# Sandwich layer on eight cores: inverse deviation of the last two output tiles on ScalarE and VectorE, and the last-but-one residual sum on GpSimd

**Trace summary.** One profiled execution on the slowest core, in us unless ns is written; L12 is line 12 of the kernel. 1 busy time (PEld: TensorE's weight loads), 2 busy tenths in 40 slices (PEclk: granted clock), 3 DMA queues, 4 the chain that ended last, 5 costly groups with the idle time before them and its releaser, 6 DMA issues.

```text
span 665.8 us, 15842 instructions; the slowest of 8 cores (658.6 to 665.8 us)
## 1 busy us (share of the span) xinstructions
PE 589.6 (89%) x4498; PEld 315.6 (47%) x4584; DVE 516.7 (78%) x1070; ACT 495.2 (74%) x961; POOL 303.8 (46%) x333
## 2 busy tenths in 40 slices
PE   0868999899998999999999999998798999999993
PEld 0434455455565555455565555544443444444441
DVE  3573498999999998998998998996636949767244
ACT  1214689889999999899899899888983485854722
POOL 2564021522522523834844743551216799777013
PEclk9988999999999999999999999999999999999998
DMA  7999998999989989998999996899998536742404
GB/s 155 152 188 164 150 193 127 166 197 169 168 176 173 167 162 190 212 148 165 179 189 160 202 166 141 155 170 308 240 251 236 159 109 227 188 159 86 146 23 158
DMA packets 215412, 114.37 MB, mean 172 GB/s; under 512 B 194080, under 2 KB 197408, under 8 KB 214944
## 3 DMA queue, kind: packets, MB, share of 16 engines
q1 hardware_dynamic: 210208, 98.67, 69.6%
q0 software_dynamic: 5120, 14.68, 15.3%
HBM read 62.99 MB, written 23.59 MB: 130 GB/s over the span
## 4 chain that ended last, share of the span: by engine, by line
PE 40%; ACT 17%; issue 14%; SPq 7%; DMA 7%; DVE 5%; ACTq 3%; POOL 2%; POOLq 2%; DVEq 2%
PE PS L638 16%; ACT Pn L1116 10%; PE PS L829 6%; PE PS L844 5%; DMA wbig<-wqkv 5%; SPq L529 4%; PE PS L815 4%; PE PS L697 4%; ACTq L1099 3%; PE PS L714 2%; DVE sneg L878 2%; SPq L601 2%; PE PS L631 1%; DMA xb<-x_ext 1%; POOLq L1254 1%
## 5 line engine op out<-in xcount | busy, mean ns | idle before, releaser
L878 DVE CUSTOM_DVE_ANT_0 sneg<-PS,mqs 128x640 f32<-128x640 f32 (+1 forms) x272 | 213.7, 811 | 31.2 <-PE PS L697 28.8
L1116 ACT ACTIVATE Pn<-sneg,nm 128x640 bf16<-128x640 f32 (+1 forms) x272 | 220.9, 814 | 22.5 <-DVE nm L878 22.5
L638 PE MATMUL PS<-wbig,xll 128*128 128x512 bf16 x737 | 177.6, 379 | 7.3 <-ACT qEO L1186 1.9
L1290 POOL TENSOR_TENSOR kqnat<-tmpAB 128x512 bf16<-128x512 f32 x74 | 94.5, 1280 | 84.8 <-DVE tmpAB L859 78.3
L638 PEld LDWEIGHTS PS<-wbig,xll 128*128 128x128 bf16 x768 | 69.7, 97 | 86.4 <-issue 13.2
L697 PE MATMUL PS<-kT,qEO 128*128 128x128 bf16 (+3 forms) x637 | 106.3, 272 | 1.2 <-DVE nm L878 0.2
L1260 POOL TENSOR_SCALAR st<-st 128x1 f32<-128x1 f32 x44 | 13.2, 301 | 167.2 <-ACT st L1100 161.5
L714 PE MATMUL PS<-v_nat,PT 128*128 128x64 bf16 x1344 | 61.3, 193 | 16.6 <-DVE nm L878 11.0
L714 PEld LDWEIGHTS PS<-v_nat,PT 128*128 128x128 bf16 x1344 | 53.6, 98 | 35.9 <-issue 21.1
L697 PEld LDWEIGHTS PS<-kT,qEO 128*128 128x128 bf16 x656 | 50.7, 98 | 25.4 <-issue 1.4
L856 DVE TENSOR_TENSOR tmpAB<-PS,sb_tabs 128x512 f32<-128x512 f32 x74 | 50.7, 685 | 15.2 <-PE PS L651 9.8
(11 more groups left out here) (106 smaller groups left out, 943.5 us busy)
## 6 DMA issues: line engine op xcount, KB each, us to landing
xb<-x_ext SPq DMA_DIRECT2D x20, 512.0 KB, 6.2
x2spill<-xb SPq DMA_DIRECT2D x17, 512.0 KB, 5.2
wbig<-wqkv POOLq DMA_DIRECT2D x12, 512.0 KB, 24.8
wbig<-wff SPq DMA_DIRECT2D x12, 512.0 KB, 6.2
kT<-x2spill SPq DMA_DIRECT2D x9, 512.0 KB, 5.6
out<-kT SPq DMA_DIRECT2D x9, 512.0 KB, 2.8
tmpAB<-x2spill SPq DMA_DIRECT2D x7, 512.0 KB, 5.5
v_nat<-x2spill SPq DMA_DIRECT2D x7, 512.0 KB, 5.7
```

The lines of the kernel that those rows point to most:

```text
L638: last = pe.matmul(PSf[:, col:col + 512], xlt_part(t, c * 128, 128), wslice(base, c, lo, 512), start=(c == 0), stop=(c == 7))
L878: ve.tensor_tensor_reduce(out=sneg[:, dst + lo:dst + 640], in0=PSf[:, col + lo:col + 640], in1=mqs[:, mcol + lo:mcol + 640], scale=-0.125, ...
L1116: sc.activation(Pn[:, dst + lo:dst + 640], sneg[:, src + lo:src + 640], AF.Exp, bias=nm[:, hc:hc + 1], scale=-1.0, accum_out=rs[:, hc:hc + ...
L1290: gp.tensor_tensor(dst[:, (i % 2) * 512:(i % 2) * 512 + 512], tmpA[:, toff:toff + 512], tmpB[:, toff:toff + 512], ALU.add).then_inc(S["nat ...
```

**Timings so far.**

| what | before |
|---|---|
| median of 3 runs (lowest, highest) | 665.6 us (665.02, 666.32) |
| profiled execution, its own time | 667.43 us |
| its span on the slowest core | 665.8 us |
| spans of the 8 cores | 658.6 to 665.8 us |
| busy PE, DVE, ACT, POOL, share of the span | 89%, 78%, 74%, 46% |
| mean granted clock of the 8 cores | 0.985 to 0.991 |

**Computes.**

```python
def ffn(x, W_r, W_k, W_v, mu_r, mu_k):
    x_prev = concat([zeros, x[:, :-1, :]], axis=1)
    xr = mu_r * x + (1.0 - mu_r) * x_prev
    xk = mu_k * x + (1.0 - mu_k) * x_prev
    r = sigmoid(einsum('btc,dc->btd', xr, W_r))
    k_act = square(relu(einsum('btc,dc->btd', xk, W_k)))
    return r * einsum('btc,dc->btd', k_act, W_v)

def _layernorm(x, eps=1e-5):
    return (x - mean(x)) / sqrt(var(x) + eps)

# attn: 16 heads of 64, rotary positions, causal window of 512
x = x + _layernorm(attn(_layernorm(x), w_qkv, w_out))
x = x + _layernorm(ffn(_layernorm(x), W_r, W_k, W_v, mu_r, mu_k))
```

**Change tried.** For tiles 14 and 15 ScalarE takes the square root of variance plus epsilon, and VectorE takes its reciprocal and the scaled mean. ScalarE evaluates one square root of a constant behind the last sigmoid. The residual sum of tile 14 goes from VectorE to GpSimd. The slots stay as they are.

```diff
 def written(eng, g):
     if g == 15:
         eng.wait_ge(S["obl"], 1)
-    elif g == 13:
-        eng.wait_ge(S["obp"], 1)
+    elif g >= 13:
+        eng.wait_ge(S["obp"], g - 12)
     else:
-        eng.wait_ge(S["ob"], g + 1 if g < 13 else g)
+        eng.wait_ge(S["ob"], g + 1)
...
 def vector_program(ve):
...
                     g = tile_at(n, "ob")
-                    if g is not None and g not in (13, 15):
+                    if g is not None and g < 13:
                         outputs(ve, g)
                     g = tile_at(n, "nb4")
-                    if g == 15:
-                        ve.wait_ge(S["rstd4"], g + 1)
+                    if g in (14, 15):
+                        ve.wait_ge(S["rstd5"], g - 13)
+                        ve.reciprocal(stat2(st4, g, 14, 1), stat2(st4, g, 14, 1))
+                        ve.drain()
                         ve.scalar_tensor_tensor(stat2(st4, g, 15, 1), stat2(st4, g, 12, 1), -1.0, stat2(st4, g, 14, 1),
                                                 ALU.mult, ALU.mult).then_inc(S["nbv"], 1)
+                    if g == 15:
                         left = ffb[:, (g % 2) * 1024:(g % 2) * 1024 + SPLIT]
...
 def scalar_program(sc):
...
                     u = tile_at(n, "fr")
                     if u is not None:
                         sig_out(sc, u)
+                    if u == 31:
+                        sc.activation(spare[:, 0:1], CE, AF.Sqrt, bias=CE, scale=1.0)
+                    g = tile_at(n, "rstd4")
+                    if g in (14, 15):
+                        sc.wait_ge(S["mv4"], g + 1)
+                        sc.activation(stat2(st4, g, 14, 1), stat2(st4, g, 13, 1), AF.Sqrt, bias=CE,
+                                      scale=1.0).then_inc(S["rstd5"], 1)
...
                     g = tile_at(n, "t2")
...
-                        if g == 15:
-                            sc.wait_ge(S["nbv"], 1)
+                        if g >= 14:
+                            sc.wait_ge(S["nbv"], g - 13)
                         else:
                             sc.wait_ge(S["nb4"], g + 1)
...
 def gpsimd_program(gp):
...
                     g = tile_at(n, "nb4")
-                    if g is not None:
+                    if g is not None and g < 14:
                         gp.wait_ge(S["mv4"], g + 1)
                         if g >= 2:
                             gp.wait_ge(S["t2"], g - 1)
                         rstd_pool(gp, stat2(st4, g, 0, 16), "rstd4")
-                        if g < 15:
-                            scaled_mean(gp, stat2(st4, g, 0, 16), "nb4")
+                        scaled_mean(gp, stat2(st4, g, 0, 16), "nb4")
                     g = tile_at(n, "ob")
-                    if g in (13, 15):
+                    if g in (13, 14, 15):
                         outputs(gp, g)
```

More of the change, by code:

```diff
@@ L351, in build_nc @@
             nm = sb("nm", [128, 32], F32)
+            spare = sb("spare", [128, 2], F32)
             rs = sb("rs", [128, 32], F32)
@@ L1007, in outputs @@
                 eng.tensor_tensor(res_tile(g)[:, lo:1024], res_tile(g)[:, lo:1024], ffb[:, fo + lo:fo + 1024],
-                                  ALU.add).then_inc(S["obp" if g == 13 else "ob" if g < 15 else "obl"], 1)
+                                  ALU.add).then_inc(S["ob" if g < 13 else "obp" if g < 15 else "obl"], 1)
             def ff_out(ve, u):
```

**Forecast.** The prediction took a chain of small steps in the last 16 us, not TensorE, to bound the kernel: 659.5 + 1.2 + 0.25 + 2.35 + 1.3 = 664.6 against 662.07, about 2.5 us more, so 668.1 us, range 666.5 to 669.6.

**Outcome.** The kernel now needs 0.56% more time.

| what | before | after |
|---|---|---|
| median of 6 runs each (lowest, highest) | 665.52 us (665.02, 667.53) | 669.54 us (668.37, 671.6) |
| ratio after to before, 95% interval | | 1.0056 [1.004, 1.0072], about 3.7 us |
| profiled execution, its own time | 667.43 us | 668.37 us |
| its span, slowest core | 665.8 us (core 0) | 666.7 us (core 1) |
| TensorE's last product ends | 655.07 | 652.24 |

The two profiled spans differ by only 0.9 us, because TensorE's last product ended 2.83 us earlier in the profiled execution of after. This point wanders between executions and cores (645.0 to 652.2 us over the eight cores of after), and TensorE's work is not touched. The last three lines of the table are therefore counted from it: 10.73 us from the last product to the end before, 14.46 after, so 3.73 us more, which is what the timed runs show.

The account below looks back on a forecast made before the run.

Parts of the forecast that it names:

- the order on ScalarE: ScalarE, kernel's end: tile 15's square root stands ahead of tile 14's scaling, which waits for tile 15's statistics; root to about 659.5.
- The table load: ScalarE, before tile 13's scaling: loading the square root's table (1.28 us) plus the constant's root (0.29) adds about 1.55 us.
- The short route: From tile 15's statistics to its scaled mean: about 0.8 us instead of 2.06 through GpSimd, so 1.3 us won.
- The sum up to GpSimd's last addition: Kernel's end: root, tile 14's scaling, hand-overs and GpSimd's sums of tiles 14 and 15 end at 664.6, against 662.07.
- the tail of stores: Kernel's end: tile 14's store now leaves just ahead of the last ones; no time was given for it.
- The rival that the second sum on GpSimd makes the loss: Kernel's end, raised for the experiments, without a chance: moving tile 14's sum back to VectorE wins 3 us or more.
- The strongest way to no loss: Kernel's end: the table load overlaps waiting, only two GpSimd sums in a row remain, about 1.0 us; time 666.5 us.

**Why the prediction was right, with one term left out of its sum.**

The prediction was 668.1 us, about 2.5 us slower; measured was 0.56% slower, about 3.7 us. The measured median, 669.54 us, lies just under the top of the predicted range (666.5 to 669.6). The direction and the mechanism were right, and one term was missing.

- **Main cause: the order on ScalarE.** The prediction said that tile 14's scaling would wait behind tile 15's square root, and that GpSimd would then add the two tiles in a row. In the trace tile 14's scaled mean is there at 653.12 and its scaling starts at 656.63, behind tile 15's root, and GpSimd's last sum ends 9.56 us after TensorE's last product, against 7.00 before. With only the order changed, tile 14's scaling ahead of tile 15's root, the kernel was 1.0013 [1.0, 1.0026] times the kernel before, and the stretch from the last product to the end fell on the slowest cores from 14.46 to 10.93 us (10.73 before the change), and on the mean of eight cores from 14.50 to 11.19 (10.70). So the order costs 3.3 to 3.5 us by the traces, late stores included, nearly all of the loss, and 0.43% or 2.9 us by the timed ratios (1.0056 less 1.0013; their intervals together allow about 1.5 to 4.2 us).
- **The table load: 1.55 us forecast, 1.6 us measured.** The load and the constant's root alone, put into the kernel before, made it 1.0027 [1.0013, 1.004] times as long, with the last sum 1.59 us later. There is no slack in front of tile 13's scaling: VectorE's next product waits for GpSimd's sum of that tile. The Trainium skill, page "ScalarE: Activation LUTs", section "What ACT_TABLE_LOAD costs", gives about 1283 ns for the load and 1380 ns of drain beside it. The load's row agrees (1.28 us), but the chain grew by the load and the 0.29 us root only, so no such drain shows here, and the measurement decides.
- **The short route: 1.3 us forecast, 1.33 us measured, and worth nothing as built.** With the root on ScalarE and the reciprocal and scaled mean on VectorE, in place of GpSimd's detour, the way from tile 15's statistics to its scaled mean took 0.73 us instead of 2.06. The prediction put the whole 2.06 us down to the detour; but one of GpSimd's one-column steps in it took 1.04 us beside VectorE's sum of tile 14 instead of 0.19, and the change moved that sum too. What the moved sum alone would have won no run shows; by these rows I estimate up to 0.85 us. In the changed kernel GpSimd's two sums hide the gain. With the order mended it counts: there the last sum ends 7.27 us after the last product, against 8.59 in the kernel before with the load alone, 1.3 us less. So with the order mended load and route nearly cancel, and the change still brings next to nothing. No run has the order mended and the load moved behind tile 13's scaling as well; the moved load won 1.5 us in the trace, and 7.27 less 1.5 is 5.8 us against 7.00, so I estimate that both together would be about 1.2 us faster than the kernel before.
- **The sum up to GpSimd's last addition: 9.5 us after TensorE's last product forecast (664.6 less 655.07), 9.56 measured.** That it fits so closely is in part luck, as two errors nearly cancel in it: GpSimd's sum of tile 14 took 2.78 us beside VectorE's last pieces instead of 2.35, and that of tile 15 0.99 instead of 1.27.
- **The step that was mis-sized: the tail of stores.** The prediction named that tile 14's store would leave just ahead of the last ones and gave it no time. It costs 1.2 us: the last store's landing took 3.1 us instead of 1.9, and from the last sum to the end it was 4.90 us instead of 3.73. With the order mended tile 14's store left early again, and this stretch was back at 3.66 us on the slowest core (3.66 to 4.42 on all eight).
- **The rival that the second sum on GpSimd makes the loss** fell: with tile 14's sum back on VectorE, behind its part of tile 15, the kernel was still 1.0047 [1.0035, 1.006] times the kernel before, because the scaling was as late as ever (4.39 us after TensorE's last product in both). With the order mended most of the loss was gone though that sum stayed on GpSimd.
- **The strongest way to no loss**, a table load that overlaps waiting, so that only the two sums in a row remain as about 1.0 us, did not come about. (The prediction gave it 666.5 us; 665.6 and 1.0 make 666.6.) Where the load was put in ScalarE's idle time, behind tile 13's scaling, the last sum ended 1.06 us later than before the change, close to that 1.0, but from there to the end it was still 4.91 us, and the kernel stayed at 1.0045 [1.0031, 1.0058] times the kernel before.

**What to carry to other kernels.**

When an engine takes over a step in a chain, look at what stands behind that step in the engine's own order: a wait put in front of work that is ready holds that work up, though no semaphore ties the two together. Here the wait for tile 15's statistics in front of tile 14's scaling cost 3.3 to 3.5 us, more than the 1.3 us that the faster step could bring. At the end of a kernel count the stores too: here one that slipped from early to last added 1.2 us to the landing of the last one.

**What was not expected of the hardware.**

VectorE's scaled mean of tile 14, one column, took 1.66 us instead of 0.16 in the changed kernel: it started at 651.46 while GpSimd was adding tile 13, and ended at 653.12, just after that sum (653.10). The reciprocal of one column at 651.22 ran beside the same sum in 0.16 us. The other way round, with tile 14's sum back on VectorE, GpSimd's short sum took 1.98 us instead of 0.99 when the sum on VectorE had started 0.09 us earlier. In the kernel before, GpSimd's one-column step at 657.79 took 1.04 us instead of 0.19 and ended at 658.83, just after VectorE's sum of tile 14 (658.78). The Trainium skill, page "SBUF — State Buffer", section "Who interferes with whom", says that an instruction of VectorE with two inputs in SBUF contends with one of GpSimd that reads SBUF, that the port pair they share is an exclusive lock, and that the order of issue decides which of the two blocks. The held scaled mean (1.66 us), the free reciprocal (0.16), GpSimd's doubled sum (1.98) and its held step (1.04) agree with it. In the changed kernel the 1.66 us cost nothing, as VectorE's next product had to wait for the same sum; with the order mended it delayed tile 14's scaling, which still came early enough.
